# Slot 0's adjacency sum takes the low parts last, and GpSimd's bias sums and weight rests are placed outside row 0's second norm

**Trace summary.** How to read it: one execution, slowest core, us unless ns; L and a number is a source line. 1 busy time by engine, 2 the same in 40 slices (tenths; PEclk the granted TensorE clock), 3 DMA queues, 4 the chain that set the end, 5 groups by cost and what they waited for, 6 DMA issues and landing times.

```text
span 158.3 us, 2547 instructions; the slowest of 8 cores (156.4 to 158.3 us)
## 1 busy us (share of the span) xinstructions
PE 145.3 (92%) x652; PEld 116.6 (74%) x652; DVE 113.4 (72%) x228; ACT 76.2 (48%) x138; POOL 33.7 (21%) x53
## 2 busy tenths in 40 slices
PE   5579899849999999999999999999999999999990
PEld 5446498627888886788888888888888888888890
DVE  0386989999589858896856968549685496544884
ACT  3235623652378347285423954239443394133831
POOL 1155681980923000400040000400004000000000
PEclk9969999995999999999999999999999999999999
DMA  4999304031053110311022110211102211011003
GB/s 107 217 225 284 130 0 70 0 35 33 2 70 80 22 33 0 83 50 50 21 62 54 44 44 4 68 50 50 33 0 66 53 42 41 0 69 65 0 4 133
DMA packets 10078, 9.48 MB, mean 60 GB/s; under 512 B 2320, under 2 KB 7312, under 8 KB 10064
## 3 DMA queue, kind: packets, MB, share of 16 engines
q1 hardware_dynamic: 8992, 7.88, 18.2%
q0 software_dynamic: 1072, 1.44, 5.4%
HBM read 4.59 MB, written 1.05 MB: 36 GB/s over the span
## 4 chain that ended last, share of the span: by engine, by line
PE 62%; DVE 10%; SPq 8%; DMA 7%; issue 7%; POOL 2%; ACT 2%; DVEq 1%; ACTq 0%; POOLq 0%
PE ps_a L358 18%; PE ps_z L367 6%; PE ps_z L368 6%; PE ps_z L369 6%; SPq L250 6%; DMA xs<-x 6%; PE ps_v L368 5%; PE ps_v L367 5%; PE ps_v L369 5%; PE ps_r L367 3%; PE ps_r L368 3%; PE ps_r L369 3%; DVE nat_lo L726 2%; POOL xs L294 2%; DVE stats L680 1%
## 5 line engine op out<-in xcount | busy, mean ns | idle before, releaser
L338 POOL DMA_DIRECT2D staging<-staging x16 | 7.9, 498 | 64.8 <-DVE staging L773 64.8
L358 PE MATMUL ps_a<-adj_hi,nat_hi 128*128 128x512 f32 x56 | 17.2, 430 | 2.7 <-ACT nat_hi L550 2.7
L358 PE MATMUL ps_a<-adj_hi,nat_lo 128*128 128x512 f32 x56 | 17.1, 423 | 2.6 <-DVE nat_lo L726 2.2
L564 ACT ACTIVATE a_hi<-ps_a 128x512 fp32r<-128x512 f32 x14 | 8.1, 594 | 21.1 <-PE ps_a L358 21.1
L734 DVE TENSOR_TENSOR a_lo<-ps_a,a_hi 128x512 fp32r<-128x512 f32 x14 | 9.5, 685 | 11.3 <-ACT a_hi L564 11.3
L358 PEld LDWEIGHTS ps_a<-adj_hi,nat_lo 128*128 128x128 f32 x56 | 11.2, 204 | 7.0 <-issue 4.7
L358 PE MATMUL ps_a<-adj_lo,nat_hi 128*128 128x512 f32 x56 | 16.1, 409 | 0.0
L358 PEld LDWEIGHTS ps_a<-adj_hi,nat_hi 128*128 128x128 f32 x56 | 11.1, 204 | 5.6 <-issue 3.1
L801 DVE TENSOR_TENSOR r<-ps_r,hu 128x512 f32<-128x512 f32 x12 | 8.3, 692 | 8.0 <-PE ps_r L369 8.0
L603 ACT ACTIVATE r<-r,gate_bias 128x512 f32<-128x512 f32 x12 | 8.4, 722 | 11.6 <-DVE r L801 11.6
L825 DVE TENSOR_TENSOR v<-v,z 128x512 f32<-128x512 f32 x10 | 6.9, 693 | 9.3 <-ACT v L629 9.3
(11 more groups left out here) (107 smaller groups left out, 350.4 us busy)
## 6 DMA issues: line engine op xcount, KB each, us to landing
staging<-staging SPq DMA_DIRECT2D x60, 32.0 KB, 1.9
xs<-x SPq DMA_DIRECT2D x4, 256.0 KB, 7.4
staging<-adj_t SPq DMA_DIRECT2D x4, 256.0 KB, 7.0
outs<-xs SPq DMA_DIRECT2D x32, 32.0 KB, 1.9
w_sum<-gate_weights SPq DMA_DIRECT2D x3, 256.0 KB, 8.7
w_sum<-gate_weights POOLq DMA_DIRECT2D x3, 256.0 KB, 4.4
staging<-staging POOLq DMA_DIRECT2D x20, 32.0 KB, 1.8
w_sum<-u_weights SPq DMA_DIRECT2D x2, 256.0 KB, 9.0
```

Of the source, the lines that this page charges most:

```text
L338: pool.dma_start(landed_square(e, (e + 2) % G), state_square(e, (e + 2) % G)).then_inc(opposite_moved[c], 16)
L358: return pe.matmul(mix_bank[q][j][:], rows[s][:, k, tile(j)], columns[:, k, :], start=start, stop=stop, skip_group_check=True)
L564: act.activation(to, sums, ACT.Copy).then_inc(a_hi_ready, 1)
```

**Old kernel.**

| what | value |
|---|---|
| median of 3 executions | 161.69 us (160.34 to 161.98) |
| the profiled execution | 159.97 us; span 158.3 us on its slowest core, 6 (cores: 156.4 to 158.3) |
| TensorE matmul busy | 145.3 us, 92% |
| VectorE, ScalarE, GpSimd busy | 113.4, 76.2, 33.7 us |
| mean granted TensorE clock, core 6 | 0.978 |
| granted clock in 26-32, 32-38, 38-44, 44-50 us | 1.00, 0.86, 0.86, 1.00 |
| TensorE matmul busy in those four stretches of 6 us | 5.21, 3.78, 6.00, 6.00 us |
| TensorE matmul busy in 50-60 and 60-80 us | 10.00 and 19.65 us |

**Reference program.**

```python
h = jnp.maximum(_layernorm(x), 0.0)
x = x + ((adj @ h) @ weight + bias)                 # L0, per batch row
h = jnp.maximum(_layernorm(x), 0.0)
h0 = h                                              # L1: three steps
for _ in range(3):
    a = adj @ h                                     # in_mat = out_mat = adj
    av = concat([a, a], -1)
    z = sigmoid(av @ w3.T + w3_b + h @ u3.T + u3_b)
    r = sigmoid(av @ w4.T + w4_b + h @ u3.T + u3_b)
    hv = tanh(av @ w5.T + w5_b + (r * h) @ u5.T + u5_b)
    h = (1 - z) * h + z * hv
x = x + h
```

**Patch.** GpSimd: row 1's bias sums wait until both rows' first-norm low parts are written, and stand ahead of the first power of row 0's second norm; the two weight sums issued by DMA are placed behind the powers; the rest of U3 waits for the low parts of row 0's second norm, that of W4 for the low parts of row 0's state. TensorE: in slot 0 both halves take high by high and high by low first (the transposes behind the first four matmuls), then low by high. ScalarE: the first state is taken ahead of W4's split.

```diff
             inverse_std(1, 1)
             add_bias(0, 1)
-            gate_sum(W4, 1)
-            inverse_std(2, 0)
-            inverse_std(2, 1)
+            pool.wait_ge(nat_lo_ready, T * 2)
             add_bias(1, 0)
             add_bias(1, 1)
+            inverse_std(2, 0)
+            gate_sum(W4, 1)
+            inverse_std(2, 1)
+            gate_sum(W3, 0)
+
+            pool.wait_ge(nat_lo_ready, T * 2 + T)
             weight_rest(pool, U3)
-            gate_sum(W3, 0)
+            pool.wait_ge(h_lo_ready, J)
             weight_rest(pool, W4)
             inverse_std(3, 0)
             inverse_std(3, 1)
...
+                if c == 0:
+                    for j in range(J):
+                        pe.wait_ge(a_lo_ready, j + 1)
+                        for i in (HIHI, HILO):
+                            if (j, i) == (0, HILO):
+                                turn_first()
+                            for k in range(T):
+                                mix(2, 0, j, k, i, start=(i == HIHI and k == 0), stop=False)
+                    for j in range(J):
+                        for k in range(T):
+                            mm = mix(2, 0, j, k, LOHI, start=False, stop=(k == T - 1))
+                        mm.then_inc(adj_done, 1)
                 order = (HIHI, LOHI, HILO) if c < ROWS else (HIHI, HILO, LOHI)
-                for j in range(J):
-                    if c == 0:
-                        pe.wait_ge(a_lo_ready, j + 1)
-                    else:
-                        pe.wait_ge(a_lo_ready, J * (c + 1) + j + 1)
+                for j in range(J if c > 0 else 0):
+                    pe.wait_ge(a_lo_ready, J * (c + 1) + j + 1)
                     for i in order:
                         for k in range(T):
-                            if c == 0 and (j, i, k) == (0, HIHI, HALF):
-                                turn_first()
                             mm = mix(2 + c, s, j, k, i, ...)
...
             norm_second(2, 1)
+            first_state(0)
             split_weight(W4)
-            first_state(0)
```

**After the run.** Faster: a run takes 2.5% less time than it did.

| | before | after |
|---|---|---|
| median | 161.62 us | 156.49 us (156.16 to 156.77) |
| span of the profiled execution, by core | 156.4 to 158.3 us | 153.5 to 155.1 us |
| TensorE matmul busy, slowest core | 145.3 us (92%) | 144.0 us (93%) |
| VectorE busy, slowest core | 113.4 us | 110.1 us |

The kernel is faster: ratio 0.9754, 95% interval 0.9709 to 0.9799, which is 4.0 us (3.2 to 4.7) of 161.62. The ratio leaves disturbed executions out, and so lies nearer 1 than the quotient of the two medians.

What follows compares the result with a forecast made beforehand. The prediction took TensorE to bound the kernel from slot 0 on: slot 0's sum ends 5.0 us earlier, less 0.6 lost behind it, net 4.4; 161.7 less 4.4 is 157.3 us, range 155.8 to 159.6.

Steps and rivals of the forecast that it cites:

- Step 1: Row 0's second norm: GpSimd's bias sums and weight rests stretch VectorE's four low parts to 4.86 us, against 1.43 in row 1.
- Step 2: Bias sums move over residuals and statistics, whose times hold; the first power comes at most 0.2 us late.
- Step 3: Slot 0's sum on TensorE ends near 36.4 instead of 41.46, 5.0 us earlier, and this should mostly reach the end.
- the 1.6 forecast for the clock: Some 1.6 of the 5.0 us in slot 0's sum, if TensorE no longer pauses long enough to be slowed.
- Step 4: Behind slot 0's sum, 0.6 of the 5.0 us is not kept, for row 1's chain and W5.
- W5, half a microsecond: W5's sum leaves GpSimd only about 3 us earlier; TensorE may wait half a microsecond, partly hidden by row 1's chain.
- row 1's chain: Row 1's transposes, DMA moves and state split, for which TensorE already waited 0.3 us, move forward about 4.6 us.
- The strongest way to the other side: Bias sums stretch residuals and statistics by 2 us, GpSimd's work queues, TensorE waits for W4 and W5: about 162.5 us.

**Why the prediction was right, and where its account was wrong.**

**The time.** Forecast were 157.3 us and a gain of 4.4 us; measured were 156.49 us and a gain of 4.0 us (3.2 to 4.7) by the ratio. Direction and size of the time hold; two terms of the sum do not.

**The main cause.** The kernel is faster because GpSimd's tensor operations no longer overlap VectorE's work in row 0's second norm. The four low parts, the two normalised tiles and the shift ahead of them took 7.1 us of VectorE before (4.86, 1.65, 0.62) and take 2.4 after (1.42, 0.81, 0.16): 4.7 us less. Of that 0.4 us goes to the second power, which starts later behind the moved bias sums, and 1.05 us to a wait of VectorE for the state's high parts. The rest, 3.2 us, is by how much earlier VectorE ends the low parts of row 0's state, and by how much earlier GpSimd, which waits for VectorE, issues W5's sum; slot 1's first state product comes 3.46 us earlier. With GpSimd's new order alone the time fell by 2.2% (ratio 0.9781), of 2.5% for the whole change (0.9754), and slot 1 was reached 3.16 us earlier of 3.46. With TensorE's and ScalarE's new orders alone it fell by 0.7% (0.9931), and there W5's sum was issued 0.7 us earlier and slot 1 reached 0.75 us earlier, though slot 0's first state product came 3.0 us earlier.

**Step 1, the overlap stretches VectorE: right.** It was read from the same low parts in row 1, which took 1.43 us with GpSimd idle; after the change row 0's take 1.42. The Trainium skill states on its page SBUF — State Buffer, section Who interferes with whom, that VectorE's second port pair is shared with GpSimd under an exclusive lock; that in VectorE's two-port modes, which tensor-scalar operations can enter, whoever issues first has the pair for the whole instruction; and that a VectorE instruction with two SBUF inputs contends with a GpSimd instruction that reads SBUF. The traces agree: in this norm only VectorE operations that read two SBUF tensors (low parts, shift) or are tensor-scalar operations (tiles 0.81 to 1.65 us) were stretched, and the residuals, which read PSUM and one SBUF tensor, were not (0.69 us).

**Step 2, residuals and statistics can bear the bias sums: right; the first power at most 0.2 us late for it: wrong, it is 0.5 late.** Under the bias sums the residual took 0.69 us and the statistics 0.75, as before. But the two-element tensor-scalar operation that feeds the first power grew from 0.16 to 0.68 us, and the powers started 0.5 and 0.4 us later. The high parts came no later all the same (6.22 us after the first residual, before 6.26), since the shift ahead of them fell from 0.62 to 0.16 us.

**Step 3, slot 0's sum ends 5.0 us earlier, at about 36.4: right for the core that was read, 36.25 from 41.30. It was wrong that this is what reaches the end.** The forecast took TensorE as the limit from slot 0 on; what sets slot 1, apart from the share of the clock below, is the chain from VectorE over GpSimd to W5's sum. In the kernel before, after the whole change, with GpSimd's order alone, with TensorE's and ScalarE's alone and with the bias sums put back, slot 1 follows the issue of that sum by 17.9 to 18.2 us (medians), while slot 0's first state product comes anywhere from 20.1 to 22.4 us ahead of slot 1. The same shows in the clock. Before the change the granted clock fell after TensorE's idle of 1.7 us on cores 0, 1, 4 and 6 (to 0.50, the level of 1.2 GHz, in 37 to 39 us on core 6), and stayed at 1.00 on the other four after the same idle. Two cores of the kernel before in the sum's second half, core 6 and then core 2:

```profile
37.45 1.91 PE L358 MATMUL ps_a<-adj_hi,nat_hi 128*128 128x512 f32 x4
39.16 1.37 PE L358 MATMUL ps_a<-adj_hi,nat_lo 128*128 128x512 f32 x4
```

```profile
37.73 1.10 PE L358 MATMUL ps_a<-adj_hi,nat_hi 128*128 128x512 f32 x4
38.67 1.10 PE L358 MATMUL ps_a<-adj_hi,nat_lo 128*128 128x512 f32 x4
```

From the second pair of high parts the sum took 11.8 to 12.0 us on the four with the lower clock and 10.4 to 10.5 on the others, a difference of 1.5 us, near the 1.6 forecast for the clock. But at slot 1 the medians differed by 0.4 us (31.45 to 32.12 against 30.99 to 31.16 from the same mark): the cores with the full clock got to W5 early and waited there, for its rest and for the reset state. So the clock's share of the gain was worth about 0.4 us, on half of the cores.

**Step 4, the part that is lost behind the sum: near in size, wrong in what it is made of.** Forecast was a loss of 0.6 us, from W5, half a microsecond, and row 1's chain. On the core that was read the sum came 4.9 us earlier and slot 1 4.15 us, both counted from row 0's first residual, so 0.8 us was lost. W5 took the half microsecond that was forecast (over the cores 0.3 to 0.5 us; the first W5 product follows the sum's end by 8.7 to 8.9 us instead of 8.41). The term that was left out is the reset state, which stands behind W5's and U5's splits on ScalarE: it held TensorE up by another 0.8 us (0.48 us of it idle; slot 1's sum follows the first W5 product by 6.39 us instead of 5.60). Against it stands 0.5 us that this core had lost on row 1's chain before the change and no longer lost. With W5's sum issued earlier both waits vanished, slot 1 came 0.88 us sooner, and the ratio to before went from 0.9754 to 0.9687; row 1's state showed as a wait only then.

That the total came out well rests in part on luck. The forecast was read from one core that had lost clock and had waited for row 1, and there slot 1 came 4.15 us earlier. The four cores that had kept their clock gained 3.25 us, because the new waits replaced waits that they already had (0.1 to 0.3 us for W5, and the same 0.8 for the reset state).

**The strongest way to the other side** (bias sums stretch the residuals by 2 us and all queues behind GpSimd) did not occur: the powers started 0.4 to 0.5 us later. With the bias sums alone put back behind the second power VectorE's norm took 1.85 us more, yet slot 1 came only 0.7 us later.

**What stays open.** ScalarE's swap of W4's split and the first state had no run of its own; that it carries the 0.3 us between GpSimd's order alone and the whole change is read from the trace, where W4's split waited 0.76 to 1.18 us for its sum ahead of the state. The moved weight rests had no run of their own either: the bias sums account for 0.7 us at slot 1, and that the weight rests account for most of the other 2.5 of GpSimd's 3.16 us is inferred by subtraction. TensorE's new order was never run alone without ScalarE's; with GpSimd's new order in place slot 0's sum ended 0.24 us earlier under the old order than under the new one.

**What to carry to other kernels.**

A wait on the busiest engine shows where it idles, not what it is worth: follow the engine that was waited for (here VectorE) past that wait, to the next thing it feeds, and see whether the busy engine would only wait there instead. In a kernel like this one, place GpSimd's tensor operations over VectorE's reads from PSUM and its statistics (0.69 and 0.75 us here, with GpSimd busy or idle), not over its SBUF-to-SBUF passes (4.86 us instead of 1.42). When a stage is moved forward, move the slow transfers that are issued behind it (here 4.3 us of an accumulating DMA) forward too: here that was worth 0.88 us.

**What the hardware showed beyond the expected.**

A VectorE operation of two elements per partition can last as long as the GpSimd operation beside it. After the change row 1's first shift started 0.02 us behind W3's rest, which took 1.28 us, and lasted 1.28 us itself; the second took 0.15 (core 6):

```profile
37.90 1.28 DVE L722 SCALAR_TENSOR_TENSOR shift<-meanvar,rstd 128x2 f32<-128x2 f32 x1
...
39.78 0.15 DVE L722 SCALAR_TENSOR_TENSOR shift<-meanvar,rstd 128x2 f32<-128x2 f32 x1
```

The operation ahead of the first power shows the same: 0.16 us alone, 0.68 beside bias sums of 0.7 us each. Which operation meets the lock goes by the order in which the two start. With GpSimd's new order alone the same shift started 0.14 us ahead of W3's rest and kept its 0.15 us, and the tiles behind it took 1.84 us instead of 0.73 (core 5):

```profile
38.67 0.15 DVE L716 SCALAR_TENSOR_TENSOR shift<-meanvar,rstd 128x2 f32<-128x2 f32 x1
38.74 1.84 DVE L722 TENSOR_SCALAR xn<-x,meanvar,rstd 128x256 f32<-128x256 f32 x2
```

The page of the Trainium skill named in step 1 states, in the same section, that issue order and not the shape of the operation decides who blocks. These rows agree. In them the price of an overlap for a small operation is the length of GpSimd's instruction, and not its own size.
